# Node update and routing as one staggered stage, with products of zeros between TensorE's steps

### Which function is being tuned?

```python
os_ = (ns * dn) @ w2_s * inv2 + sc_s                 # dn = rsqrt(max(deg, 1))
ov  = (nv * dn) @ w2_v * inv2 + sc_v
os_ = os_ * rsqrt(mean(os_ * os_) + EPS) * g_s
ov  = ov * rsqrt(mean(ov * ov) + EPS) * g_v
x = x + concat(os_, ov) + mix(xn)
h = layernorm(x)
probs = softmax(h @ gate_w + gate_b)                 # 8 experts
idx = argmax(probs)
pos = running count of each expert's tokens - 1
buf[idx, pos] = h                                    # kept if pos < C, else dropped
x = x + experts(buf)[idx, pos] * prob
```

### What was edited?

The two stages become one, `stage_finish`, without loops: 92 steps ("slots"), in each of which every engine does one tile of each part of the work, the parts lagging behind each other by fixed numbers of steps. A tile's product is made in step n, its gain is applied in step n + 10, its statistics are taken in step n + 20, it is normalized in step n + 29, turned in n + 30 and multiplied by the gate's weights in n + 32; a group's rows are chosen, counted and placed 39 to 42 steps behind its first product. TensorE issues 16 products of zeros at the start, then one per step, and three per step in steps 30 to 78. The normalized rows are written straight to the buffer that is scattered, without VectorE's copy (L1734). The results of the update, and the rows to scatter, take the place of the message sums in SBUF. The statistics' root is taken group by group, so ScalarE's square roots and exponentials alternate. Loads of weights and the stores of `acc` to the output are spread over the steps. The experts' buffers move into the memory of the sums.

```diff
@@ program
-            stage_gnn(k)
-        with ExitStack() as experts:
-            expert_weights(k, experts)
-            stage_route(k)
+            expert_weights(k, sums)
+            stage_finish(k)
             stage_experts(k)
@@ stage_finish
+    GAIN, STATS, NORM = 10, 20, 29
+    SLOTS = NT + NORM + 14
...
+        def tile_at(slot, lag):
+            return range(max(slot - lag, 0), min(slot - lag + 1, NT))
+        def group_at(slot, lag):
+            q, u = divmod(slot - lag, T)
+            return (q,) if u == 0 and 0 <= q < NG else ()
...
+            def _(pool):
...
+                for slot in range(SLOTS):
+                    for q in group_at(slot, GAIN + T):
+                        if q < NG - 1:
+                            add_acc(q)
+                    for q in group_at(slot, NORM + 13):
+                        wait(pool, rows_ready, q)
+                        for n in range(q * T, (q + 1) * T):
+                            pool.indirect_dma_start(k.buf, bass.IndirectOffsetOnAxis(ap=rows[:, n:n + 1], axis=0), tn[:, n, :], None)\
+                                .then_inc(scattered, 16)
...
+            def _(dve):
...
+                for slot in range(SLOTS):
+                    for n in tile_at(slot, 0):
+                        combine(n)
+                    for n in tile_at(slot, GAIN):
+                        gain_of(n)
...
+                    for n in tile_at(slot, STATS):
+                        if n < LAST * T:
+                            statistics(n)
...
+                    for q in group_at(slot, NORM + 10):
+                        centre(q)
+                    for q in group_at(slot, NORM + 11):
+                        choose(q)
+                    for q in group_at(slot, NORM + 13):
+                        place_rows(q)
...
+            def _(act):
...
+                for slot in range(SLOTS):
+                    for n in tile_at(slot, NORM):
+                        norm(n)
+                    for n in tile_at(slot, NORM + 2):
+                        turn_copy(n)
+                    for n in tile_at(slot, 1):
+                        square(n)
+                    for q in group_at(slot, T + 1):
+                        root_squares(q)
...
+                    for q in group_at(slot, NORM + 10):
+                        exp(q)
...
+            def _(pe):
+                def keep_busy(times):
+                    for _ in range(times):
+                        nc.tensor.matmul(pZ[:, :], zero_b[:, :], zeros, start=True, stop=True)
+                pe.wait_ge(zeroed, 1)
+                keep_busy(16)
+                pe.wait_ge(ready, 1)
...
+                for slot in range(SLOTS):
+                    keep_busy(3 if NORM < slot <= NT + NORM else 1)
+                    for n in tile_at(slot, 0):
+                        product(n)
+                    for n in tile_at(slot, NORM + 1):
+                        turn(n)
+                    for n in tile_at(slot, NORM + 3):
+                        gate(n)
+                    for q in group_at(slot, NORM + 12):
+                        counts(q)
```

More of the change, by code:

```diff
@@ L1 @@
+import math
 from contextlib import ExitStack
@@ L1384, in act, with stage_finish @@
                 m.then_inc(self.out_normed.sem, 1)
-def stage_gnn(k):
-    nc, t, NT, D, N = k.nc, k.t, k.NT, k.D, k.N
+def stage_finish(k):
+    nc, t, NT, D, N, W = k.nc, k.t, k.NT, k.D, k.N, k.W
+    X, CAP = k.NEXP, k.CAP
     T = 7
     NG = NT // T
-    assert NG * T == NT and NG % 2 == 1 and T % 2 == 1
+    GAIN, STATS, NORM = 10, 20, 29
+    SLOTS = NT + NORM + 14
+    assert NG * T == NT and NG >= 5
     with ExitStack() as c:
         def sb(name, shape, dt=F32):
-            return c.enter_context(nc.sbuf_tensor("g_" + name, shape, dt))
+            return c.enter_context(nc.sbuf_tensor("f_" + name, shape, dt))
         def bank(name):
-            return c.enter_context(nc.psum_tensor("g_" + name, [P, 512], F32))
+            return c.enter_context(nc.psum_tensor("f_" + name, [P, 512], F32))
         def sem(name):
-            return new_sem(k, c, "g_" + name)
+            return new_sem(k, c, "f_" + name)
+        tile = k.sums[:, :].rearrange("p (n c) -> p n c", c=CNT)
+        o, o2, tn = tile[:, :, D:2 * D], tile[:, :, 0:D], tile[:, :, 0:W]
+        junk = o2
+        stats = k.stats
         sc = sb("sc", [P, 2, T, D])
@@ L1414, in stage_gnn @@
[L1414 to L1429, removed]
@@ L1633, in stage_route @@
-        s = lambda name: Signal(sem(name), lead=LEAD)
-        tn_kept, logit, centred, expd, chosen, counted, rows_ready = (s(x) for x in (
-            "tn_kept", "logit", "centred", "expd", "chosen", "counted", "rows_ready"))
-        def groups(eng, body):
-            with eng.Fori(0, NG // 2) as i:
-                for j in range(2):
-                    body(i * 2 + j, j, False)
-            body(NG - 1, 0, True)
+        pG, pT, pL = [bank("pG0"), bank("pG1")], [bank("pT0"), bank("pT1")], [bank("pL0"), bank("pL1")]
@@ new lines, in stage_finish @@
+        pCS, pZ = bank("pCS"), bank("pZ")
+        pC, pS = pCS[:, 0:64], pCS[:, 64:128]
+        zero_b = sb("zero_b", [P, P], BF16)
+        zeros = zero_b[:, 0:1].to_broadcast([P, 512])
+        w_in, gate_in, ready, degree, rooted = sem("w_in"), sem("gate_in"), sem("ready"), sem("degree"), sem("rooted")
+        set_up, masks, linked, copied = sem("set_up"), sem("masks"), sem("linked"), sem("copied")
+        zeroed = sem("zeroed")
+        scattered, ahead_in, kept_out = sem("scattered"), sem("ahead_in"), sem("kept_out")
@@ new lines, in stage_finish @@
+        sc_in = [sem("sc_in0"), sem("sc_in1")]
+        s = lambda name: Signal(sem(name))
+        through, with_sc, squares, eps_in, rms_ready, inv_ready, gained, added = (s(x) for x in (
+            "through", "with_sc", "squares", "eps_in", "rms_ready", "inv_ready", "gained", "added"))
+        stat, var_ready, sd_ready, ln_ready = (s(x) for x in ("stat", "var_ready", "sd_ready", "ln_ready"))
+        tn_ready, turned, turned_ready, gated = (s(x) for x in ("tn_ready", "turned", "turned_ready", "gated"))
@@ new lines, in stage_finish, with after, group @@
+        logit, centred, expd, chosen, counted, rows_ready = (s(x) for x in (
+            "logit", "centred", "expd", "chosen", "counted", "rows_ready"))
+        def after(eng, signal, n):
+            if n >= 0:
+                wait(eng, signal, n)
+        def group(q):
+            return slice(q * T, (q + 1) * T)
+        def tile_at(slot, lag):
[3 more added lines that the diff above has]
+            return (q,) if u == 0 and 0 <= q < NG else ()
@@ L1646, in _ @@
             def _(sp):
[L1647 to L1652 removed]
+                for to, of in ((0, "L0_gnn_w2_s"), (1, "L0_gnn_w2_v")):
+                    sp.dma_start(w2r[:, to, :], t[of]).then_inc(w_in, 16)
+                sp.dma_start(gv[:, :], t["L0_gnn_g_v"].partition_broadcast(P)).then_inc(w_in, 16)
+                sp.dma_start(gain[:, 0:MUL], t["L0_gnn_g_s"].partition_broadcast(P)).then_inc(w_in, 16)
+                n = 0
+                for q in range(NG):
+                    after(sp, with_sc, (q - 1) * T - 1)
+                    sp.dma_start(sc[:, q % 2], k.sctab[q * T * P:(q + 1) * T * P, :].rearrange("(t p) c -> p t c", p=P)).then_inc(sc_in[q % 2], 16)
+                    if q == 1:
+                        for ch in range(2):
+                            sp.dma_start(gw[:, ch, :], t["L0_ffn_gate_w"][ch * P:(ch + 1) * P, :]).then_inc(gate_in, 16)
+                        sp.dma_start(gb[:, :], t["L0_ffn_gate_b"].partition_broadcast(P)).then_inc(gate_in, 16)
+                    if q in (2, 3):
+                        n += load_expert_weights(k, sp, q - 2, q - 2, ahead_in)
+                for q in range(NG):
+                    wait(sp, added, q)
                     a, b = q * T, min((q + 1) * T, NT - 1)
@@ L1674, in _, with add_acc @@
                                         base=-1, pattern=[[1, P]], channel_multiplier=-1).then_inc(masks, 1)
-                for n in range(NT):
-                    if n % T == 0:
-                        wait(pool, rows_ready, n // T)
-                    pool.indirect_dma_start(k.buf, bass.IndirectOffsetOnAxis(ap=rows[:, n:n + 1], axis=0), tn[:, n, :], None)\
-                        .then_inc(scattered, 16)
+                def add_acc(q):
+                    wait(pool, gained, q)
+                    r, of = k.acc[:, group(q), :], o2[:, group(q), :]
+                    nc.gpsimd.tensor_tensor(r[:, :, 0:MUL], r[:, :, 0:MUL], of[:, :, 0:MUL], ALU.add)
+                    for d in range(3):
+                        v = r[:, :, MUL + d::3]
+                        m = nc.gpsimd.tensor_tensor(v, v, of[:, :, (d + 1) * MUL:(d + 2) * MUL], ALU.add)
+                    m.then_inc(added.sem, 1)
+                for slot in range(SLOTS):
[7 more added lines that the diff above has]
+                                .then_inc(scattered, 16)
```

(190 more changed lines are left out.)

282 lines of the change are left out of this document (28 added, 254 removed).

### Where does the old version spend its time?

The page is one execution under the profiler, slowest core; times in us unless marked ns, Lnnn a source line. Parts: engine busy times, 40 slices in busy tenths (PEclk is TensorE's granted clock), DMA queues, the critical chain, the costliest instruction groups (busy, mean ns, idle before and its releaser), DMA issues. The chain is left out here.

```text
span 3121.1 us, 70786 instructions
## 1 busy us (share of the span) xinstructions
PE 2767.0 (89%) x16494; PEld 2111.0 (68%) x16601; DVE 2257.2 (72%) x7307; ACT 1874.1 (60%) x4558; POOL 1929.2 (62%) x1955
## 2 busy tenths in 40 slices
PE   0997899999999999879999999999997954999998
PEld 0886556655556555668888888888886954666675
DVE  3898777777777677579999999999997664223223
ACT  6785555555555555468888888887886342222322
POOL 5563777777777777667777777777775225332232
PEclk9998999999999999989999999999999555999999
DMA  7643333333333333356666666666667252122320
GB/s 195 238 163 107 129 125 129 127 128 121 127 126 128 128 124 127 115 188 210 209 211 209 210 212 206 214 207 206 215 208 136 83 160 96 63 69 63 114 65 10
DMA packets 238192, 460.32 MB, mean 147 GB/s; under 512 B 52982, under 2 KB 152842, under 8 KB 237880
## 3 DMA queue, kind: packets, MB, share of 16 engines
q0 software_dynamic: 88144, 239.64, 23.2%
q1 hardware_dynamic: 148390, 219.08, 22.2%
q10 hardware_dynamic: 1600, 0.92, 0.2%
HBM read 290.77 MB, written 175.44 MB: 149 GB/s over the span
## 5 line engine op out<-in xcount | busy, mean ns | idle before, releaser
L1054 POOL DMA_INDIRECT s_y<-ysctab,s_w x830 | 799.5, 963 | 265.9 <-issue 255.1
L1186 PE MATMUL s_pO<-s_eq,s_msg 128*128 128x128 f32 x6640 | 914.4, 281 | 36.1 <-DVE s_msg L1153 27.2
L1186 PEld LDWEIGHTS s_pO<-s_eq,s_msg 128*128 128x128 f32 x6640 | 845.6, 192 | 138.9 <-issue 120.9
L786 POOL DMA_INDIRECT rec<-e_rec,e_place x784 | 758.6, 968 | 265.5 <-issue 201.3
L1102 ACT COPY sums<-s_pO x831 | 483.2, 582 | 208.8 <-PE s_pO L1186 207.4
L1181 PE MATMUL s_pO<-s_zero_b 128*128 128x512 bf16 x725 | 277.1, 382 | 30.1 <-issue 22.4
L951 PE MATMUL e_pW<-e_fc,e_h 64*128 64x256 f32 x1568 | 298.2, 460 | 2.9 <-DVE e_rec L880 2.4
L879 DVE TENSOR_SCALAR e_rec<-e_pW,e_shb 128x128 f32<-128x128 f32 x392 | 136.3, 348 | 225.0 <-PE e_pW L951 224.0
L1082 ACT ACTIVATE s_eq<-iota,s_w 128x128 f32<-128x128 f32 x830 | 287.5, 397 | 11.3 <-DMA s_w<-rec 11.3
L1143 DVE TENSOR_TENSOR s_ev<-s_y,s_w 128x384 f32<-128x384 f32 x415 | 227.2, 548 | 41.7 <-DMA s_y<-ysctab,s_w 39.9
L800 ACT ACTIVATE e_h<-e_pH 128x512 f32<-128x512 f32 x196 | 117.1, 597 | 197.2 <-PE e_pH L936 137.4
(11 more groups left out here) (301 smaller groups left out, 4929.6 us busy)
## 6 DMA issues: line engine op xcount, KB each, us to landing
s_w<-rec SPq DMA_DIRECT2D x208, 528.0 KB
s_y<-ysctab,s_w POOLq DMA_INDIRECT x830
ysctab<-n_ysc SPq DMA_DIRECT2D x49, 256.0 KB, 2.1
rec<-e_rec,e_place POOLq DMA_INDIRECT x784
buf<-e_zeros SPq DMA_DIRECT2D x48, 172.0 KB, 2.8
x_w<-in_L_ffn_w SPq DMA_DIRECT2D x16, 512.0 KB, 5.4
x_w<-in_L_ffn_w SPq DMA_DIRECT2D x8, 1024.0 KB, 7.6
x_xb<-buf SPq DMA_DIRECT2D x8, 952.0 KB
```

The lines of the kernel that those rows point to most:

```text
L786: pool.indirect_dma_start(k.rec, bass.IndirectOffsetOnAxis(ap=place[:, j, g:g + 1], axis=0), rec[:, j, g, :], None).then_inc(sent[j].sem, 16)
L1054: pool.indirect_dma_start(y[:, s_, :], None, k.ytab, bass.IndirectOffsetOnAxis(ap=w[:, c_, q, D + 1:D + 2].bitcast(I32), axis=0)).then_inc ...
L1186: add = nc.tensor.matmul(pO[:, bass.ds(at[q] + a * P, P)], msg[:, m % 4, g % 2, 2 * a:2 * a + 2, :].rearrange("p b u -> p (b u)"), eq[:, m ...
```

### What were the times without the change?

| what | value |
|---|---|
| median of 3 runs | 3124.79 us (3121.55 to 3124.94) |
| the profiled execution | 3122.87 us, span 3121.1 us |
| granted TensorE clock, whole span | 0.934 |
| last work of the message sums | about 2408 us from the span's start |
| node update | about 2408 to 2524 us |
| routing | about 2524 to 2643 us |
| the experts' stage begins | 2643 us |

### What happened to the run time?

New time over old: 0.9934, so faster.

The changed kernel takes 3102.22 us (median of 11 runs, 3094.95 to 3120.35) against 3123.33 us before (11 runs, 3119.7 to 3127.07): ratio 0.9934, 95% interval 0.9923 to 0.9946, so 21.1 us or 0.7% less. The profiled execution took 3104.17 us, span 3102.4 us, granted clock 0.952 (before 0.934).

What follows compares the result with a forecast made beforehand. TensorE, at half clock, was taken to set the pace of both stages. Steps of 45, 65 and 62 us plus ends of 12 and 18 make 202 instead of 235 us; with 4 us from the experts, 3088 us, between 3055 and 3140.

Steps and rivals of the forecast that it cites:

- the direction: Whole kernel: faster, with chance 0.82, against 0.04 for the same and 0.14 for slower.
- That the stage would save 33 us: Node update and routing joined: 202 us instead of about 235 us.
- 45 us for the first 30 steps: Joined stage, first 30 steps: about 30 x 1.5 = 45 us.
- 65 for the 20 with all parts: Joined stage, the 20 steps in which both parts run: 20 x 3.27 = 65 us.
- 62 for the rest: Joined stage, next 29 steps with turn, gate and three zeros: 29 x 2.15 = 62 us.
- 12 at the start: Joined stage, its start: 12 us for the first loads.
- 18 at the end: Joined stage, its end: 18 us for the last group's choice and its scatter.
- The price of a step at full clock: TensorE's steps: product 1.12 us, turn and gate 1.0 us, each product of zeros 0.38 us.
- That the zeros would hold the full clock: TensorE in the joined stage: full clock held likelier than half, as the sums just before ran at it with zeros.
- That the experts would start 4 us faster: Experts' stage: another 4 us may come from its starting with a faster clock.
- The forecast was 37 us less: Whole kernel: about 37 us saved, to 3088 us.
- The strongest way to the other side: Joined stage: clock stays at half despite zeros, stage 298 us, kernel about 3188 us; slower given 0.14.

Runs made afterwards that it cites:

- the second profile of the changed kernel: The changed kernel run once more with no edit, beside the kernel before on the same chip: 3101.99 us, ratio 0.9926.

### Why the prediction had the direction and only part of the size

The main cause of the 21.1 us is the joined stage, the node update and the routing in one: from the end of the message sums to the start of the experts it took 231.3 us before and 198.8 us after. With every product of zeros taken out of the joined stage it still took only 209.0 us at half clock, and the zeros put into the two stages of the kernel before, and nothing else changed, made them 234.4 us. So about 22 us come from joining. In these figures of single executions some 3 us are chance, as the changed kernel's stage took 198.8 us in one and 195.7 us in another.

Joining works by taking waits away: product, turn and gate kept TensorE busy for 161 us before and for 163 us in the joined stage without zeros, both at half clock, but its waits up to the experts' first rows add up to 59.4 us before, 24.1 of them between the two stages, and to 35.8 us in the joined stage. Some 4.5 us come from writing the loops out, which alone gave 226.8 us. The joined stage also leaves out VectorE's copy of the rows (14.1 us of VectorE's time before) and spreads the loads; what these give was not measured by itself.

About 10 us come from the zeros, in the first 30 steps: they take 45.0 us with one zero per step, and 16 ahead of the first, and 54.6 us without. From the first turn to the end of the last it is 117.1 us with three zeros per step, 124.5 us with one and 116.4 us with none, so there the three win back no more than they cost. Some 12 us of the gain are lost ahead of the stage, where the change alters nothing.

**That the stage would save 33 us: the sum came out (32.5 us) by luck, as errors in its terms cancelled.** The forecast had 45 us for the first 30 steps, 65 for the 20 with all parts (product, turn and gate), 62 for the rest, 12 at the start and 18 at the end, 202 us in place of 235. Measured were 45.0, 58.3, 58.8, 8.3 and 28.5 us, 198.8 in place of 231.3 (from the first product at 2433.20, the first turn at 2478.18, the 21st at 2536.48, the end of the last at 2595.26).

*The price of a step at full clock was too high.* It was put together from the durations of single instructions: 3.27 us for a step with all parts, where starts lie 2.08 us apart (2485.76 to 2487.84 us), and 1.5 us for a step with the product and one zero, where they lie 1.05 us apart (2440.07 to 2441.12 us). The largest part is the product of zeros, priced at its 0.38 us of duration, where three of them take 0.65 us up to the next start (2543.09 to 2543.74 us), 0.22 us each. The Trainium skill, "TensorE: Matmul & The Clock Gate", section "Single matmul latency", has (398 + N) / 2.4 ns for one product, by which 379 ns is the estimate at 512 columns, and its section "Wait — 56ns, not 53.3ns?" has 215.7 ns from start to start; by that the trace's 379 ns is a latency and its 217 ns the cost, and the trace agrees.

*That the zeros would hold the full clock was wrong.* Its mean was 0.79, 0.71 and 0.79 in the three phases, and a step with all parts at half clock took 3.97 us. Each fall of the clock to half within the steps (at 2459.4, 2503.8, 2551.6 and 2568.6 us) came during one of the four waits of TensorE that are longer than 0.8 us, or at most 1.1 us after its end. They stand in its timeline, where the bracket is the wait before the start:

```profile
2458.31 1.10 PE L1779 MATMUL f_pG<-f_w,sums 128*128 128x64 f32 x8 [1.44 <-DVE sums L1560]
...
2503.49 0.40 PE L1807 MATMUL f_pCS<-f_onehot,f_before 128*128 128x56 f32 x2 [1.16 <-DVE f_onehot L1652]
...
2554.90 0.66 PE L1787 MATMUL f_pT<-ident,sums 128*128 128x128 f32 x2 [6.41 <-ACT f_tT L1742]
...
2568.30 0.41 PE L1787 MATMUL f_pT<-ident,sums 128*128 128x128 f32 x2 [3.75 <-ACT f_tT L1742]
```

In the second profile of the changed kernel the same four waits stand (1.45, 1.17, 6.29 and 3.71 us), each again with a fall, during it or about 2 us after its end at the latest. That a wait makes the clock fall was not tried by itself, and waits are not all of it: after the first two falls the clock stayed at half for 20.5 and 37.5 us of steps without any such wait.

*What the zeros are worth was not weighed.* By the prediction's own prices the same steps at half clock and without zeros take 30 x 1.74 + 20 x 3.29 + 29 x 1.55 = 163 us, less than its 172 us with them. So its sum put the whole saving down to joining, without saying so; measured were 171.0 us without zeros (from the first product to the end of the last turn) and 162.1 us with them.

*The end was too short in the forecast*, 18 us for 28.5. After the last gate the last group's choice runs to 2604.4 us, GpSimd then issues the last seven of its scatters, 1.27 us apart, until 2614.6 us, and 9.14 us pass before its first instruction of the experts' stage (8.00 us before).

**That the experts would start 4 us faster did not happen.** TensorE stands for 26.95 us until their first rows have landed, as it did before (26.9 us), and its clock is back at half by 2599.3 us. From their first instruction to the end it was 477.4 us and became 478.7 us.

**That nothing changes ahead of the stage was assumed without a word, and this is the step that failed by most.** The forecast was 37 us less, and the pair of profiled executions shows 18.7 us: 0.5 us are missing in the stage, 5.3 behind it and 12.5 ahead of it. The message sums end at 2424.95 us instead of 2412.41. GpSimd's indirect transfers are what grew, each by a little. The kernel before, from its page:

```profile
L1054 POOL DMA_INDIRECT s_y<-ysctab,s_w x830 | 799.5, 963 | 265.9 <-issue 255.1
...
L786 POOL DMA_INDIRECT rec<-e_rec,e_place x784 | 758.6, 968 | 265.5 <-issue 201.3
```

and the changed kernel:

```profile
L1053 POOL DMA_INDIRECT s_y<-ysctab,s_w x830 | 804.0, 969 | 266.2 <-issue 256.0
...
L785 POOL DMA_INDIRECT rec<-e_rec,e_place x784 | 767.0, 978 | 264.3 <-issue 207.7
```

(804.0 - 799.5) + (767.0 - 758.6) = 12.9 us of busy time, while the idle time before them hardly moved: the 12.5 us. In the joined kernel without zeros the same sum is 21.1 us, and its message sums end 21.7 us later than before. The delay goes with the built program: the median transfer of the records took 960 ns in all four profiled kernels with two stages, 969 ns in both profiles of the changed kernel, and 972 ns in the joined kernel without zeros and with one zero per step, which differ from the changed kernel in TensorE's products of zeros alone. Writing out VectorE's loops, or all loops of the two stages, left it at 960 ns. What in the joined program makes these transfers longer stays open; where the experts' buffers lie, and the joined stage's program as a whole, were not told apart.

**The strongest way to the other side, a clock that stays at half, did not come about as a whole, and it was overpriced.** It was to cost 63 us over before. It too was priced by durations, a step with all parts and three zeros at 5.07 us, where starts lie 3.97 us apart (2518.89 to 2522.86 us). With a step of product and one zero at 2.03 us (2471.37 to 2473.40 us of the kernel with one zero per step) and one of turn, gate and three zeros at 2.38 us (2571.46 to 2573.84 us), the steps are 30 x 2.03 + 20 x 3.97 + 29 x 2.38 = 209 us, and with the measured ends of 8.3 and 28.5 us the stage is 246 us: an estimate, without waits, of some 15 us over before. So its sign would have held, and no run shows three zeros per step at half clock throughout. With one zero per step the clock was 0.50 from the time that all parts ran, and the kernel was still faster than before, 3116.27 against 3128.55 us on one chip. The two stages before ran at half clock too, and TensorE stood between them for 24.1 us.

### What carries over to other kernels?

Price an instruction of a stream by the distance of starts, not by its duration, and a stage by its own two ends: a total can hide a gain in one place and a loss in another that the edit does not touch. Products of zeros are worth their time only where TensorE sets the pace and the clock that they win shortens more real work than they add: here one per step, after 16 at the start, gave 10 us in the steps with the product alone, and three per step gave nothing over none in the steps behind them or in the two old stages. In a staggered pipeline, look for the few long waits of the pacing engine before adding more work to keep it busy; here every fall of the clock within the steps came with one, though it was not tried whether the clock holds without them.

### What was not expected of the hardware?

VectorE's gain (two inputs in SBUF, L1576) took 0.35 us on the mean where GpSimd's additions to `acc` did not run at the same time (84 of them) and 1.18 us where they did (14), while the combination that reads PSUM and SBUF (L1560) took 0.48 us in either case. From the timeline of the changed kernel:

```profile
2453.43 1.89 DVE L1576 SCALAR_TENSOR_TENSOR sums<-sums,f_inv,f_gain 128x64 f32<-128x64 f32 x2
2453.83 3.82 POOL L1516 TENSOR_TENSOR acc<-acc,sums 128x448 f32<-128x448 f32 x3
2455.24 0.47 DVE L1560 SCALAR_TENSOR_TENSOR sums<-f_pG,f_dn,f_sc 128x256 f32<-128x256 f32 x1
2455.63 2.23 DVE L1576 SCALAR_TENSOR_TENSOR sums<-sums,f_inv,f_gain 128x64 f32<-128x64 f32 x2
```

The pair of gains that takes 0.61 us elsewhere takes 1.89 and 2.23 us here, and TensorE's wait of 1.44 us at 2456.9 us is for VectorE. The Trainium skill, "SBUF — State Buffer", section "SBUF: two separate sides", says that a VectorE instruction with two SBUF inputs and a GpSimd instruction that reads SBUF shut each other out for the whole instruction; the trace agrees, with 1.18 us beside the additions and 0.35 us apart from them. In the node update of the kernel before, all but 3 of the gains ran apart from those additions.

GpSimd's additions also stand behind the longest wait. They queue behind seven scatters, and VectorE's statistics wait for them 6.13 us, from which ScalarE's normalization and TensorE's 6.41 us follow:

```profile
2546.79 0.97 POOL L1526 DMA_INDIRECT buf<-sums,f_rows  x1 [0.30 <-issue]
2547.78 1.14 POOL L1513 TENSOR_TENSOR acc<-acc,sums 128x448 f32<-128x448 f32 x1
2548.86 3.67 POOL L1516 TENSOR_TENSOR acc<-acc,sums 128x448 f32<-128x448 f32 x3
...
2552.56 0.43 DVE L1594 BATCH_NORM_STATS2 stats<-acc 128x6 f32<-128x256 f32 x1 [6.13 <-POOL acc L1516]
```

And an identical instruction, GpSimd's indirect transfer, had a median of 960, 969 or 972 ns by the program that it was built into, though the part of the program that issues it was the same.
